# Local attention layers: the mask added by VectorE operations that also take the maxima, in place of mask matmuls, with the engine queues in another order

### What is the reference?

```python
def local_attention(q, k, v):
    b, h, n, d = q.shape
    w = WINDOW                                  # 32
    nw = n // w
    ...
    bk2, bv2 = (look(bk), look(bv))             # each window sees itself and the one before
    mask = (it < jb) | (it > jb + w) | (jb == -1)
    sim = jnp.einsum('bhwie,bhwje->bhwij', bq, bk2) * QK_SCALE
    sim = jnp.where(mask, -jnp.finfo(sim.dtype).max, sim)
    attn = jax.nn.softmax(sim, -1)
    out = jnp.einsum('bhwij,bhwje->bhwie', attn, bv2)
    return out.reshape(b, h, n, d)

for i in range(DEPTH):                          # 6
    x = attn_layer(shift_tokens(x), Wqkv[i], q_scale[i], k_scale[i], Wo[i]) + x
    x = ffn_layer(shift_tokens(x), ln_g[i], ln_b[i], W1[i], b1[i], W2[i], b2[i]) + x
```

### What was edited?

The four mask matmuls of an item and the bf16 identity they needed are gone; the mask tile is now f32. The score matmuls of each window form a group of their own. In the maxima, four VectorE operations (one for each window, 64 columns) take the place of one reduction: each reads the scores from PSUM, adds the mask from SBUF, writes the sum back to the same place in PSUM and takes its maximum. The lists of stages of TensorE, ScalarE, VectorE and GpSimd are ordered anew, with the same stages and offsets.

```diff
-        MSKB = sb("MSKB", [P, 2, 2 * P], BF16)
+        MSKB = sb("MSKB", [P, 2, 2 * P])
-        IDB = sb("IDB", [P, P], BF16)
@@ scores (TensorE)
-                for c, r, q in HEADS:
-                    e.matmul(PS[q, B_ITEM[n % 2], 0:4 * DH], IDB[r, r.start:r.start + WIN], MSKB[r, j, :],
-                             start=True, stop=False, skip_group_check=True)
                 for u in range(4):
                     for c, r, q in HEADS:
                         a = j * HALF + u * WIN
                         i = e.matmul(PS[q, B_ITEM[n % 2], u * DH:(u + 1) * DH],
                                      qk[r, p, c * HALF + u * WIN:c * HALF + (u + 1) * WIN],
-                                     lk[r, 2 * g + c, a:a + 2 * WIN],
-                                     start=False, stop=(u == 3), skip_group_check=True)
+                                     lk[r, 2 * g + c, a:a + 2 * WIN], start=True, stop=True)
@@ maxima (VectorE)
-                e.tensor_reduce(top, PS[:, B_ITEM[n % 2], 0:4 * DH].rearrange("p (u k) -> p u k", u=4),
-                                AX.X, ALU.max).then_inc(s_mx, 1)
+                l, j, g = place(n)
+                x = PS[:, B_ITEM[n % 2], 0:4 * DH]
+                for u in range(4):
+                    c = slice(u * DH, (u + 1) * DH)
+                    i = e.tensor_tensor_reduce(out=x[:, c], in0=x[:, c], in1=MSKB[:, j, c], scale=1.0, scalar=-BIG,
+                                               op0=ALU.add, op1=ALU.max, accum_out=top[:, u:u + 1])
+                i.then_inc(s_mx, 1)
@@ order of TensorE's stages
-                (values, 4, -3), (project, 4, 0), (scores, 4, -1), (half_centre, 1, 0), (project, 4, 1), (project_v, 4, 0),
-                (half_variance, 1, 0), (early, 8, -1), (norms, 4, 0), (project, 4, 2), (norms, 4, 1), (values, 4, -2),
-                (early, 8, 0), (scores, 4, 0), (project_out, 4, -3), (values, 4, -1), (scores, 4, 1), (early, 8, 1),
-                (project_out, 4, -2), (project_out, 4, -1), (norms, 4, 2), (early, 8, 2), (centre, 1, -1), (project, 4, 3),
-                (variance, 1, -1), (early, 8, 3), (project_v, 4, 2), (scores, 4, 2), (values, 4, 0), (early, 8, 4), (early, 8, 5),
+                (values, 4, -3), (project, 4, 0), (scores, 4, -1), (half_centre, 1, 0), (project_v, 4, 0), (norms, 4, 0),
+                (half_variance, 1, 0), (early, 8, -1), (project, 4, 1), (project, 4, 2), (values, 4, -2), (scores, 4, 0),
+                (early, 8, 0), (norms, 4, 1), (project_out, 4, -3), (project_out, 4, -2), (values, 4, -1), (early, 8, 1),
+                (scores, 4, 1), (project_out, 4, -1), (project_v, 4, 2), (early, 8, 2), (norms, 4, 2), (centre, 1, -1),
+                (project, 4, 3), (early, 8, 3), (variance, 1, -1), (values, 4, 0), (scores, 4, 2), (early, 8, 4), (early, 8, 5),
                 (gate, 1, -1), (hidden, 1, -1), (early, 8, 6), (project_out, 4, 0), (norms, 4, 3), (down, 1, -1)],
@@ order of VectorE's stages
-                (partners, 4, 1), (sums, 4, -1), (turn, 4, -2), (rotary, 4, 1), (half_apply, 1, 0), (partners, 4, 2), (keys, 4, 0),
-                (turn, 4, -1), (maxima, 4, 0), (keys, 4, 1), (rotary, 4, 2), (maxima, 4, 1), (quantize, 7, 1), (quantize, 7, 2),
-                (sums, 4, 0), (middle, 1, -1), (turn, 4, 0), (quantize, 7, 3), (partners, 4, 3), (quantize, 7, 4), (keys, 4, 2),
-                (normed, 1, -1), (sums, 4, 1), (rotary, 4, 3), (quantize, 7, 5), (turn, 4, 1), (maxima, 4, 2), (weights_before, 1, -1),
-                (gated, 1, -1), (weights_between, 1, -1), (finish, 1, -1), (weights_behind, 1, -1), (join, 2, 1), (keys, 4, 3)],
+                (turn, 4, -2), (partners, 4, 1), (keys, 4, 0), (partners, 4, 2), (half_apply, 1, 0), (sums, 4, -1), (rotary, 4, 1),
+                (turn, 4, -1), (maxima, 4, 0), (keys, 4, 1), (maxima, 4, 1), (quantize, 7, 1), (quantize, 7, 2), (middle, 1, -1),
+                (sums, 4, 0), (rotary, 4, 2), (quantize, 7, 3), (turn, 4, 0), (quantize, 7, 4), (sums, 4, 1), (partners, 4, 3),
+                (keys, 4, 2), (quantize, 7, 5), (normed, 1, -1), (maxima, 4, 2), (rotary, 4, 3), (weights_before, 1, -1),
+                (gated, 1, -1), (weights_between, 1, -1), (turn, 4, 1), (finish, 1, -1), (weights_behind, 1, -1), (keys, 4, 3), (join, 2, 1)],
```

More of the change, by code:

```diff
@@ L340, in masks_pool @@
             chain(e.memset(MSKB[:, 0, 0:WIN], MASKED))
-            e.wait_ge(s_mat[1], 16)
-            chain(e.tensor_copy(IDB[:, :], IDN))
         def mod_pool(e):
@@ L778, in local_act @@
                 (norms, 4, -1), (exps_high, 4, -2), (evac_early, 8, -2), (evac, 4, -3), (squares, 4, 0), (magnitudes, 2, 0),
-                (exps_low, 4, -1), (exps_high, 4, -1), (half_square, 1, 0), (squares, 4, 1), (evac_early, 8, -1), (evac_v, 4, 0),
-                (half_deviation, 1, 0), (norms, 4, 0), (evac_early, 8, 0), (norms, 4, 1), (squares, 4, 2), (evac, 4, -2),
+                (evac_v, 4, 0), (exps_low, 4, -1), (half_square, 1, 0), (norms, 4, 0), (evac_early, 8, -1), (exps_high, 4, -1),
+                (half_deviation, 1, 0), (squares, 4, 1), (evac_early, 8, 0), (evac, 4, -2), (squares, 4, 2), (norms, 4, 1),
                 (exps_low, 4, 0), (evac, 4, -1), (evac_early, 8, 1), (magnitudes, 2, 1), (exps_high, 4, 0), (exps_low, 4, 1),
-                (exps_high, 4, 1), (evac_early, 8, 2), (weights, 1, -1),
-                (spread, 1, -1), (norms, 4, 2), (evac_early, 8, 3), (deviation, 1, -1),
-                (squares, 4, 3), (evac_v, 4, 2), (gate_table, 1, -1), (evac, 4, 0), (evac_early, 8, 4), (gates, 1, -1),
+                (evac_v, 4, 2), (evac_early, 8, 2), (exps_high, 4, 1), (weights, 1, -1), (spread, 1, -1), (norms, 4, 2), (evac_early, 8, 3),
+                (deviation, 1, -1), (evac, 4, 0), (gate_table, 1, -1), (squares, 4, 3), (gates, 1, -1), (evac_early, 8, 4),
                 (exps_low, 4, 2), (evac_early, 8, 5)],
@@ L991, in local_pool @@
             rounds([
-                (rotated, 4, 0), (add, 4, 0), (divide, 4, -1), (rotated, 4, 1), (add, 4, 1), (rotated, 4, 2), (add, 4, 2),
-                (signs, 2, 0), (divide, 4, 0), (table, 2, 4), (signs, 2, 1), (weights, 1, -1), (divide, 4, 1), (table, 2, 5), (rotated, 4, 3),
-                (add, 4, 3), (divide, 4, 2)],
+                (rotated, 4, 0), (add, 4, 0), (rotated, 4, 1), (divide, 4, -1), (add, 4, 1), (rotated, 4, 2), (divide, 4, 0),
+                (signs, 2, 0), (add, 4, 2), (table, 2, 4), (signs, 2, 1), (weights, 1, -1), (divide, 4, 1), (rotated, 4, 3), (table, 2, 5), (add, 4, 3),
+                (divide, 4, 2)],
                 (signs,))
```

### Where does the old version spend its time?

How to read it: one execution, slowest core, us unless ns; L and a number is a source line. 1 busy time by engine, 2 the same in 40 slices (tenths; PEclk the granted TensorE clock), 3 DMA queues, 4 the chain that set the end, 5 groups by cost and what they waited for, 6 DMA issues and landing times.

```text
span 420.0 us, 18616 instructions; the slowest of 8 cores (415.5 to 420.1 us)
## 1 busy us (share of the span) xinstructions
PE 377.7 (90%) x7738; PEld 314.1 (75%) x7738; DVE 298.8 (71%) x862; ACT 302.0 (72%) x920; POOL 217.4 (52%) x251
## 2 busy tenths in 40 slices
PE   7899997999979999999999999999998885797986
PEld 6676666788868888778787878788887774564765
DVE  1588726585756887878787979767675767998396
ACT  2378735689886988798898889888989564574441
POOL 1146517684846666666676667665563101765010
PEclk9999999899998999999999999999999999999999
DMA  6994015000061004200330024000000000000000
GB/s 151 310 338 141 0 52 151 5 5 3 4 202 55 3 3 174 83 3 4 129 130 4 3 83 173 5 3 4 4 3 3 3 2 0 2 0 2 2 2 12
DMA packets 10479, 23.72 MB, mean 56 GB/s; under 512 B 1086, under 2 KB 8476, under 8 KB 9628
## 3 DMA queue, kind: packets, MB, share of 16 engines
q1 hardware_dynamic: 10396, 22.54, 16.8%
HBM read 22.40 MB, written 0.13 MB: 54 GB/s over the span
## 4 chain that ended last, share of the span: by engine, by line
PE 52%; DVE 19%; ACT 5%; issue 4%; POOL 1%; DVEq 0%; ACTq 0%; POOLq 0%
PE PS L480 10%; PE PS L517 6%; PE PS L558 6%; PE PS L502 5%; PE PS L532 5%; PE PS L571 4%; PE PS L515 3%; PE PS L527 3%; PE PS L596 2%; DVE bm L1236 2%; DVE SH L1249 2%; DVE sm L1265 2%; PE PS L609 2%; PE PS L618 2%; DVE rq L816 2%
## 5 line engine op out<-in xcount | busy, mean ns | idle before, releaser
L701 ACT ACTIVATE SH<-PS,nb,rq 128x64 f32<-128x64 f32 x192 | 75.4, 400 | 10.1 <-DVE nb L831 10.0
L971 POOL TENSOR_TENSOR qk<-t,rt 128x512 f32<-128x512 f32 x48 | 62.2, 1296 | 17.2 <-DVE t L805 12.4
L979 POOL TENSOR_TENSOR SH<-SH,rs 128x256 f32<-128x256 f32 x48 | 29.5, 615 | 69.7 <-DVE rs L840 56.8
L962 POOL TENSOR_TENSOR rt<-rt,LT 128x512 f32<-128x512 f32 x48 | 61.1, 1273 | 5.2 <-DVE rt L795 5.1
L480 PE MATMUL PS<-XS,WL 128*128 128x128 f32 x384 | 53.7, 284 | 1.7 <-DVE XS L330 0.6
L480 PEld LDWEIGHTS PS<-XS,WL 128*128 128x128 f32 x384 | 48.5, 195 | 4.4 <-issue 1.8
L558 PEld LDWEIGHTS PS<-lpt,lv 32*64 32x64 f32 x1728 | 31.1, 134 | 14.5 <-issue 13.0
L558 PE MATMUL PS<-lpt,lv 32*64 32x64 f32 (+1 forms) x1728 | 36.0, 221 | 5.3 <-ACT lv L677 2.7
L667 ACT ACTIVATE sq<-PS 128x512 f32<-128x512 f32 x48 | 28.3, 589 | 14.7 <-DVE rt L795 14.7
L701 ACT ACTIVATION_READ_ACCUMULATOR SH<-PS,nb,rq 128x1 f32 x192 | 38.0, 198 | 0.0
L795 DVE STREAM_SHUFFLE rt<-PS 128x512 f32<-128x512 f32 x48 | 35.6, 741 | 0.4
(11 more groups left out here) (207 smaller groups left out, 880.9 us busy)
## 6 DMA issues: line engine op xcount, KB each, us to landing
WL<-in_wl SPq DMA_DIRECT2D x6, 2048.0 KB, 10.3
WB<-in_w SPq DMA_DIRECT2D x8, 512.0 KB, 8.1
W<-in_f SPq DMA_DIRECT2D x6, 341.0 KB
WM<-in_wmod SPq DMA_DIRECT2D x2, 384.0 KB, 7.0
W<-in_f SPq DMA_DIRECT2D x6, 128.0 KB
TAB<-in_tabs SPq DMA_DIRECT2D x1, 512.0 KB, 8.7
WG<-in_wgu SPq DMA_DIRECT2D x2, 128.0 KB, 7.3
W<-in_f SPq DMA_DIRECT2D x6, 42.5 KB
```

What stands on the lines that cost most here:

```text
L701: x = e.activation(pe_[:, p, u * DH:(u + 1) * DH], PS[:, B_ITEM[n % 2], u * DH:(u + 1) * DH], ACT.Exp, bias=nb[:, p, u:u + 1], scale=rq[:, ...
L962: e.tensor_tensor(x, x, table, ALU.mult).then_inc(s_t2, 1)
L971: e.tensor_tensor(qk[:, p, :], t1[:, p, :], rt[:, p, :], ALU.add).then_inc(s_add, 1)
L979: e.tensor_tensor(pn[:, p, 0:256].rearrange("p (g k) -> p g k", g=4), pe_[:, p, 0:256].rearrange("p (g k) -> p g k", g=4), rs[:, p, 0:4].u ...
```

### How fast was the old version?

| what | before |
|---|---|
| median of 3 runs | 427.26 us (426.33 to 429.19) |
| the profiled execution | 422.21 us |
| its span on the slowest core | 420.0 us (cores 415.5 to 420.1) |
| TensorE matmuls busy | 377.7 us (90%) |
| TensorE weight loads busy | 314.1 us (75%) |
| VectorE busy | 298.8 us (71%) |
| ScalarE busy | 302.0 us (72%) |
| GpSimd busy | 217.4 us (52%) |
| chain that ended last | PE 52%, DVE 19%, ACT 5%, issue 4% |

### What did the forecast say?

The prediction took TensorE to bound the local layers: 427.3 us, less 12 for the removed mask matmuls, plus 5 for the fused VectorE operations, new orders neutral, gives about 420 us, range 412 to 428.

### Did it help?

Slower: a run takes 2.0% more time than it did.

With the change the kernel takes 436.7 us (median of 4 runs, 431.8 to 437.1) where the kernel before takes 427.9 us: 2.0% longer, ratio 1.020 with a 95% interval of 1.013 to 1.027. I had forecast 420 us.

A forecast was written before the change was run, and what follows sets the result against it.

The forecast's parts named there:

- the new orders could be counted as neutral: Stage lists of four engines: moving scores and norms apart was counted as zero, since nothing in the profile prices it.
- TensorE is the bound: Local layers: TensorE sets the pace, with matmuls in flight 20.28 of 21 us, against VectorE 16.53 and ScalarE 18.42.
- the mask matmuls on its chain give back 0.22 to 0.29 us an item, about 12 us: TensorE, local layers: removing four mask matmuls per item gives back 10.6 to 13.9 us over 48 items.
- the fused operations add 0.3 to 0.6 us an item, of which 4 to 6 us come back as time: VectorE maxima: four operations of 0.17 to 0.25 us replace a 0.43 us reduction; about a third costs time.
- The slack of VectorE: VectorE, local rounds: about 18.3 us of work still fits in a round TensorE could do in about 20.
- The strongest way to the other side: Scores and values: TensorE waits 0.8 us per item for nearly full VectorE, 38 us less 12 and about 20: 433 us.

### Why was the prediction wrong?

The main cause of the longer time is the new order of the queues, not where the mask is added. With the old operations and the new order alone the kernel was 2.2% slower than before (435.3 us beside 425.2, interval 1.3 to 3.0%), the whole loss; with the new operations and the old order alone it was not measurably different (423.8 us beside 425.2, ratio 0.997, 0.992 to 1.001). The two add up: 427.9 - 1.4 + 10.1 makes 436.6 us, and 436.7 us were measured. I had forecast -12 and +5 us for the operations, 7 us of gain where 1.4 us were measured (not told from none), and nothing for the order.

- **That the new orders could be counted as neutral.** This is the step that failed. I had written that nothing in the profile prices them, and took zero. Alone they cost 10.1 us. With the new operations in both kernels, nearly all of it lies in two places (the means over the eight cores of one profiled execution of each kernel).
- **The first place is the drain behind the last half layer: 5.6 us.** From the last squared centre (a ScalarE operation that runs once in each half layer's feed-forward) to the end it took 87.0 us with the old order and 92.6 us with the new one. In VectorE's new queue a stage of four quantizing operations stands ahead of the last normalisation, and in ScalarE's the copy of an early projection stands behind the gates. On core 5 TensorE waits 3.05 us instead of 0.56, its granted clock then falls from 2.4 to 1.2 GHz for a while (0.57 of full as the mean from 338 to 342 us), and its last matmuls stand behind a projection that waits for ScalarE. With these two stages alone put back, this piece was 87.0 us on all eight cores and the whole kernel 429.8 us beside 423.9: the excess fell from 8.8 to 5.9 us. This experiment shows the cause of this part. About 1.0 of the 5.6 us lies later, in the second block, where on three cores a scan on VectorE ran beside a GpSimd operation and took ten times as long.
- **The second place is the rounds of the local layers, one for each half layer: 4.7 us.** Eleven half layers take 240.3 us with the change and 235.6 us with its operations and the old order. On core 5 TensorE waited 20.3 us for the keys (written by VectorE, read by the scores) instead of 7.3 us. Which stage does it stays open. Moving one item's norms forward cut this wait to 8.4 us and gave no time back, as the waits for ScalarE's squares, which the norms read, grew from 0.8 to 9.9 us; moving the squares ahead of ScalarE's table load left the half layers at 239.7 us. Putting back the old queues of TensorE and ScalarE, or of VectorE and GpSimd, gave 453.3 and 487.9 us, so no pair of queues carries the loss by itself. Nor do collisions of VectorE's small minimum with GpSimd explain it alone: with the norms moved forward the minima were 7.3 us shorter in all on core 5, and the half layers no shorter.
- **That TensorE is the bound, and that the mask matmuls on its chain give back 0.22 to 0.29 us an item, about 12 us.** The term was several times too large. The scores start 0.12 us after the mask matmuls, whose time runs on beside them; the two took 0.74 us together, and the scores alone take 0.65. That is 0.09 us, 4.3 us in 48 items. With the mask left out altogether the kernel gained only 2.2 us (423.0 beside 425.2 us). Part of what was freed turned into waits: the idle time of TensorE in front of the scores grew from 6.0 to 7.5 us on core 5. And in the profiled execution two cores lost 3.8 us in the second block, behind a stretch at the lower clock.
  The Trainium skill, "TensorE: Matmul & The Clock Gate", section "The mechanism" of its part on packing, says that matmuls on different tiles of the array overlap in time. By that rule a sum over such matmuls prices them too high. The trace agrees: four mask matmuls of 0.28 us each end 0.29 us after the first starts, and the scores start beside them.
- **That the fused operations add 0.3 to 0.6 us an item, of which 4 to 6 us come back as time.** The mechanism was right and both sizes were too high: 0.24 us an item, since the four start 0.14 to 0.15 us apart, and in the time of the kernel 0.9 us (from the kernel without any mask to the one with these operations and the old order; 1.6 us in the eleven half layers). The slack of VectorE held them, as forecast.
- **The strongest way to the other side** was that the new operations make VectorE nearly full and TensorE wait for it. With these operations and the old queues VectorE was busy 174.7 us of 220 us, and TensorE's wait for the keys was 7.3 us. So it was not this. The time did come out on the other side, past my upper bound of 428 us, but for a reason that I had given no price. With the old order the new operations stayed within my range of 412 to 428 us, in its upper half (423.8 us).

### What carries over to other kernels?

A change that moves work from one engine to another and orders the queues anew is two changes; when the profile has no price for the order, that is no reason to take zero, and the range has to hold it. Read the order first where it is cheapest to read, in the ramp and the drain: which operation that nobody waits for now stands ahead of the one that ends the stage. A piece of the chain of waits is not the gain from removing its instructions; look at when the next instruction starts, above all where small matmuls run beside each other.

### What did the runs show of the hardware?

VectorE's tiny minimum of four columns (L807, 0.17 us in the median) lasted 0.97 to 1.19 us once in each of the twelve half layers of core 5 with the change; in each of the twelve, GpSimd was in an operation that had started 0.09 to 0.34 us ahead of it, and the minimum ended just behind that operation. One of them, TensorE's line last:

```profile
89.84 1.19 DVE L807 TENSOR_SCALAR rq<-rn 128x4 f32<-128x4 f32 x1
90.94 0.41 DVE L809 SCALAR_TENSOR_TENSOR lk<-rn,qk 128x256 f32<-128x256 f32 x1
```

```profile
89.73 1.26 POOL L959 TENSOR_TENSOR rt<-rt,LT 128x512 f32<-128x512 f32 x1
```

```profile
91.40 0.65 PE L525 MATMUL PS<-lk,qk 64*32 64x64 f32 x32 [1.17 <-DVE lk L809]
```

GpSimd starts at 89.73 and is through at 90.99; the minimum starts at 89.84 and the keys follow at 90.94, and TensorE has then waited 1.17 us. In the kernel before the minimum in the same place of the round takes 0.86 us on its chain, so the collision itself is not new. The Trainium skill, "SBUF — State Buffer", section "Who interferes with whom", says that VectorE and GpSimd share one pair of ports and that whichever of certain operations starts first holds it to its end; the trace agrees.

Is it what makes the half layers long? All 48 minima of core 5 together, before, with the change, and with the norms of one item moved forward (busy us, mean ns):

```profile
L816 DVE TENSOR_SCALAR rq<-rn 128x4 f32<-128x4 f32 x48 | 14.8, 309 | 5.0 <-ACT rn L689 4.6
```

```profile
L807 DVE TENSOR_SCALAR rq<-rn 128x4 f32<-128x4 f32 x48 | 20.6, 428 | 6.9 <-ACT rn L681 6.6
```

```profile
L807 DVE TENSOR_SCALAR rq<-rn 128x4 f32<-128x4 f32 x48 | 13.3, 277 | 4.9 <-ACT rn L681 4.6 <-issue 0.3
```

The change made the minima 5.8 us longer in all. With the norms moved forward this excess was gone, and the eleven half layers still took 241.2 us. So these collisions alone do not explain the 4.7 us.

The same happened in the second block of core 5 after the change: a scan of 16 columns on VectorE took 1.86 us instead of 0.19, beside a GpSimd operation of 1.90 us that had started 0.09 us ahead of it. It had come late because TensorE's scores in front of it took 2.08 us instead of 1.14, behind 2.33 us of idle time, in a stretch with a granted clock of 0.57 of full (362 to 366 us). The eight cores price it. From the input `H` of the second block to the end it took 75.0 us on the five cores without such a scan, 77.6 us on the two with one (cores 3 and 5) and 79.5 us on the one with two (core 0). Without the mask and with the old queues, cores 1 and 3 had two each and took 79.0 us where the others took 75.2 or 75.3. In these cases scores of about 2.08 us stood 3.4 to 3.5 us ahead of the long scan; with the two stages put back three cores had such slow scores and no long scan, and took 75.2 or 75.3 us. So the time went with the collision, 1.9 to 2.6 us for each, and not with the slow scores alone. That a slow stretch of TensorE moves the scan into the collision is argued from these orders of events; no run moved the scan by itself.
